# Turned probability blocks brought to their partitions by transfers over DRAM, with the value products behind the next queries

### Which function is being tuned?

```python
h_q = (x @ w_q.T).reshape(b, lq, H, DH)
h_k = (key_value_states @ w_k.T).reshape(b, lk, H, DH)
h_v = (key_value_states @ w_v.T).reshape(b, lk, H, DH)
score = jnp.einsum('bqhd,bkhd->bhqk', h_q, h_k)
score = score + position_bias[None]
m = attention_mask[:, None]
score = jnp.where(m, score, -jnp.inf)
score = jax.nn.softmax(score, axis=-1)
score = jnp.where(m, score, 0.0)
attn = jnp.einsum('bhqk,bkhd->bqhd', score, h_v).reshape(b, lq, H * DH)
out = attn @ w_out.T
return hidden_states + out
```

### What was edited?

After the block transpose of a quarter, SyncE stores the blocks in four transfers (one for each strip of 32 partitions, 64 KB each, in pieces of 512 bytes) to a DRAM scratch `turned`, waits until all four have landed, and loads the scratch in one transfer of 256 KB into `pt`, with 2 KB for each partition. The twelve ScalarE copies and the four VectorE transposes go. `pt` has its columns in another order, which TensorE reads as pieces of 32 columns. On TensorE the value products stand behind the queries of the next quarter, on ScalarE the copy of the queries ahead of that of the head output. On SyncE one load of weights moves from the first to the second quarter of a group. The last four quarters keep their turning on TensorE. The round trip is issued ahead of the other loads of the same turn of SyncE's loop.

```diff
--- before.py
+++ after.py
@@ -83,7 +83,7 @@
 
 
 def decoder_layer(nc, x, ctx_t, mask, conv_w, conv_b, wq, wk, wv, bq, bk, bv, wo, bo, proj_w, proj_b,
-                  pos, lnw, xq, xk, xv, xo, aw, bw, br, out, keys):
+                  pos, lnw, xq, xk, xv, xo, aw, bw, br, out, keys, turned):
     with ExitStack() as ctx:
         def sb(name, shape, dt=F32):
             return ctx.enter_context(nc.sbuf_tensor(name, shape, dt))
@@ -175,7 +175,8 @@
         h1 = [pt[:, 0, :], pt[:, 1, :], qt[:, :], kt_[:, :]]
 
         turned_in = blocks[:, :].rearrange("p (j b k) -> p j b k", j=P // SQ, b=HB)
-        pt_b = pt[:, 0, :].rearrange("p (b q) -> p b q", b=HB)
+        pt_i = pt[:, 0, :].rearrange("p (i x) -> p i x", i=P // SQ)
+        pt_b = pt[:, 0, :].rearrange("p (i b k) -> p b i k", i=P // SQ, b=HB)
 
         ones = causal
         colsum = hb[0][:, 0:P + E]
@@ -231,7 +232,7 @@
         kt_ld = [sem("kt_ld0"), sem("kt_ld1")]
         xs_mm, xs_max, xs_exp, xs_rcp, xs_norm, bm_rdy = (
             sem("xs_mm"), sem("xs_max"), sem("xs_exp"), sem("xs_rcp"), sem("xs_norm"), sem("bm_rdy"))
-        xb_rdy, xp_own = sem("xb_rdy"), sem("xp_own")
+        xb_rdy, xt_st, xp_ld = sem("xb_rdy"), sem("xt_st"), sem("xp_ld")
         xt_mm, xp_sb, xpv_mm, xo_hi, xo_lo, xo_mm, xo_add = (
             sem("xt_mm"), sem("xp_sb"), sem("xpv_mm"), sem("xo_hi"), sem("xo_lo"), sem("xo_mm"), sem("xo_add"))
 
@@ -378,6 +379,19 @@
                 src = xw[m][bass.ds((g + 1) * GROUP + h, 1), :, :].rearrange("a p c -> (a p) c")
                 sp.dma_start(ring[:, slot_of(pos), :], src).then_inc(w_ld[slot_of(pos)], 16)
 
+            def turned_blocks(c):
+
+
+                sp.wait_ge(xb_rdy, c + 1)
+                if not isinstance(c, int) or c:
+                    sp.wait_ge(xpv_mm, c)
+                for i in range(P // SQ):
+                    t = slice(i * SQ, (i + 1) * SQ)
+                    sp.dma_start(turned[:, :, i, :].rearrange("j r x -> r j x"),
+                                 turned_in[t, :, :, :].rearrange("r j b k -> r j (b k)")).then_inc(xt_st, 16)
+                sp.wait_ge(xt_st, 64 * c + 64)
+                sp.dma_start(pt_i[:, :, :], turned.rearrange("j r i x -> (j r) i x")).then_inc(xp_ld, 16)
+
             def next_key(g, q):
 
                 sp.wait_ge(xs_mm, 8 * g + q)
@@ -386,9 +400,12 @@
             with sp.Fori(0, GROUPS - 1) as g:
                 for q in range(1, 9):
                     next_key(g, q)
+                    turned_blocks(8 * g + q - 1)
                     if q == 1:
-                        for j in range(GROUP):
+                        for j in range(GROUP - 1):
                             group_load(g, j)
+                    if q == 2:
+                        group_load(g, GROUP - 1)
                     if q > GROUP:
                         h = q - GROUP - 1
                         sp.wait_ge(bm_rdy, 8 * g + GROUP + h + 1)
@@ -404,6 +421,8 @@
                         group_load(g, 11)
             for q in range(1, 7):
                 next_key(GROUPS - 1, q)
+                if q <= GROUP:
+                    turned_blocks(8 * (GROUPS - 1) + q - 1)
 
             for b in range(B):
                 sp.wait_ge(f_add, b + 1)
@@ -784,21 +803,12 @@
 
             def quarter(c, q, back, tail=False):
                 probabilities(c)
+                queries(c + 1)
                 if back:
                     head_hi_out(c - 1)
-                queries(c + 1)
                 if not tail:
                     if isinstance(c, int) and c == 0:
-                        act.wait_ge(k_mm, made("S4", KP - 1))
                         act.wait_ge(k_dv, joined("C12", KP - 1))
-                        act.wait_ge(k_st["C21"], 16 * KP)
-                    act.wait_ge(xb_rdy, c + 1)
-                    for i in range(P // SQ):
-                        for j in range(P // SQ):
-                            if i != j:
-                                ins = nc.scalar.copy(pt_b[j * SQ:(j + 1) * SQ, :, i * SQ:(i + 1) * SQ],
-                                                     turned_in[i * SQ:(i + 1) * SQ, j, :, :])
-                    ins.then_inc(xp_sb, 1)
                     act.wait_ge(xv_mm, c + 5)
                     u = (q // GROUP + 1) % 2
                     nc.scalar.copy(vals[:, u, q % GROUP, :], J1[:, :]).then_inc(xv_sb, 1)
@@ -1173,7 +1183,7 @@
                     if isinstance(c, int) and c > END:
                         dve.wait_ge(xt_mm, c - END)
                     elif not isinstance(c, int) or c:
-                        dve.wait_ge(xp_own, c)
+                        dve.wait_ge(xb_rdy, c)
                     nc.vector.memset(scratch[:], 0.0)
                     for b in range(HB):
                         nc.vector.tensor_tensor_reduce(
@@ -1196,21 +1206,14 @@
                     dve.wait_ge(xo_hi, c)
                     nc.vector.tensor_tensor(r_o[:, 1, :], TX[:, :], r_o[:, 0, :].bitcast(F32), ALU.subtract)\
                         .then_inc(xo_lo, 1)
-                if turn:
-                    own_blocks()
 
             def turn_blocks(c):
 
 
                 dve.wait_ge(xs_norm, c + 1)
+                if not isinstance(c, int) or c:
+                    dve.wait_ge(xt_st, 64 * c)
                 nc.vector.transpose(turned_in, scb.rearrange("p b (j k) -> p j b k", k=SQ)).then_inc(xb_rdy, 1)
-
-            def own_blocks():
-
-                for i in range(P // SQ):
-                    t = slice(i * SQ, (i + 1) * SQ)
-                    ins = nc.vector.transpose(pt_b[t, :, t], scb[t, :, t])
-                ins.then_inc(xp_own, 1)
 
             def add_out(c, n, first=0, end=HB):
 
@@ -1610,26 +1613,23 @@
 
                 at = PER_GROUP * g + G0 + PER_GROUP * (q // 8)
                 def values_out():
-                    pe.wait_ge(xp_sb, c)
-                    pe.wait_ge(xp_own, c)
+                    pe.wait_ge(xp_ld, 16 * c)
                     if isinstance(c, int) and c == 1:
                         pe.wait_ge(k_dv, joined("C12", KP - 1))
                     for b in range(HB):
                         t = slice(b * P, (b + 1) * P)
-                        ins = nc.tensor.matmul(TX[:, t], vals[:, np_, b, hp * P:(hp + 1) * P], pt[:, 0, t],
+                        ins = nc.tensor.matmul(TX[:, t], vals[:, np_, b, hp * P:(hp + 1) * P], pt_b[:, b, :, :],
                                                start=True, stop=True)
                     ins.then_inc(xpv_mm, 1)
 
                 scores(g, q)
                 first = isinstance(c, int) and c < 2
-                if back and not first:
-                    values_out()
                 if n_next == 0:
                     pe.wait_ge(w_lo, PER_GROUP * g + G0 + PER_GROUP * ((q + 1) // 8) + SLOT["q"][h_next] + 1)
                 if first:
                     pe.wait_ge(k_dv, joined("u3", KP - 1))
                 queries(J0, h_next, n_next)
-                if back and first:
+                if back:
                     values_out()
                 pe.wait_ge(xv_sb, c + 4)
                 if not tail:
@@ -1702,7 +1702,7 @@
 
             def value_products(c):
                 hp, n = c % GROUP, c // GROUP % 2
-                pe.wait_ge(xp_sb, c + 1)
+                pe.wait_ge(xp_sb, c - END + 1)
                 for b in range(HB):
                     t = slice(b * P, (b + 1) * P)
                     ins = nc.tensor.matmul(TX[:, t], vals[:, n, b, hp * P:(hp + 1) * P], pt[:, 0, t],
@@ -1835,6 +1835,7 @@
         args.append(nc.dram_tensor(f"in_{name}", v.shape, _mybir.dt.from_np(v.dtype), kind="ExternalInput").ap())
     args.append(nc.dram_tensor("out_x", (B, P, D), _mybir.dt.float32, kind="ExternalOutput").ap())
     args.append(nc.dram_tensor("keys", (2 * XH, P, HALF), _mybir.dt.float32).ap())
+    args.append(nc.dram_tensor("turned", (P // SQ, SQ, P // SQ, P), _mybir.dt.float32).ap())
     decoder_layer(nc, *args)
     r = _run(nc, [arrays], core_ids=[0])
     return r.results[0]["out_x"]
```

### What did one profiled run look like?

One profiled execution on the slowest core, in us unless ns is written; L12 is line 12 of the kernel. 1 busy time (PEld: TensorE's weight loads), 2 busy tenths in 40 slices (PEclk: granted clock), 3 DMA queues, 4 the chain that ended last, 5 costly groups with the idle time before them and its releaser, 6 DMA issues.

```text
span 1025.1 us, 17532 instructions
## 1 busy us (share of the span) xinstructions
PE 995.6 (97%) x5372; PEld 835.4 (81%) x5372; DVE 705.5 (69%) x2216; ACT 603.6 (59%) x1939; POOL 231.1 (23%) x217
## 2 busy tenths in 40 slices
PE   7998998899999999999999999999999999999988
PEld 6877776788787878888888888888888888888876
DVE  7338888799898756665765755756765855856456
ACT  3128777433444366666766767676676766667531
POOL 2604514636475101101010110101011010111100
PEclk9999999999999999999999999999999999999999
DMA  8101101344354433212311421321321221310102
GB/s 263 62 21 42 53 11 43 113 164 145 134 185 165 149 111 104 80 43 65 98 54 42 109 64 41 110 64 41 89 75 51 87 76 41 97 48 30 32 1 82
DMA packets 52597, 84.20 MB, mean 82 GB/s; under 512 B 7232, under 2 KB 14400, under 8 KB 52544
## 3 DMA queue, kind: packets, MB, share of 16 engines
q1 hardware_dynamic: 49680, 82.33, 25.3%
q10 hardware_dynamic: 2864, 1.22, 0.5%
HBM read 64.65 MB, written 18.87 MB: 81 GB/s over the span
## 4 chain that ended last, share of the span: by engine, by line
PE 85%; DVE 6%; POOL 3%; ACT 3%; issue 2%; DMA 0%; SPq 0%; DVEq 0%; POOLq 0%; ACTq 0%
PE bank L1357 23%; PE bank L1358 22%; PE bank L1359 22%; PE bank L1601 5%; PE bank L1619 5%; PE bank L1451 2%; POOL acc L526 1%; PE bank L1490 1%; ACT sc L665 1%; PE bank L1460 1%; POOL sc L532 1%; PE bank L1695 1%; PE bank L1681 1%; DMA acc<-in_x 0%; DVE vals L1093 0%
## 5 line engine op out<-in xcount | busy, mean ns | idle before, releaser
L799 ACT COPY pt<-blocks 32x128 f32<-32x128 f32 x720 | 213.5, 297 | 14.2 <-DVE blocks L1206 5.2
L448 POOL TENSOR_TENSOR bm<-maskb,pb 128x512 f32<-128x512 bf16 x64 | 75.5, 1180 | 556.1 <-DVE nmx L1179 556.1
L770 ACT ACTIVATE sc<-sc,nmx 128x128 f32<-128x128 f32 x256 | 99.8, 391 | 116.9 <-DVE nmx L1179 116.9
L1179 DVE CUSTOM_DVE_ANT_0 sc<-bank,bm 128x128 f32<-128x128 f32 x256 | 58.9, 286 | 77.2 <-issue 77.1
L1357 PE MATMUL bank<-r_q,r_o 128*128 128x512 f32 x256 | 102.1, 399 | 5.5 <-DVE r_o L1197 5.5
L1357 PE MATMUL bank<-r_x,r_a 128*128 128x512 f32 x256 | 105.1, 411 | 0.0
L1358 PE MATMUL bank<-r_q,r_o 128*128 128x512 f32 x256 | 100.6, 393 | 0.0
L1359 PE MATMUL bank<-r_q,r_o 128*128 128x512 f32 x256 | 100.6, 393 | 0.0
L1358 PE MATMUL bank<-r_x,r_a 128*128 128x512 f32 x256 | 99.9, 390 | 0.0
L1359 PE MATMUL bank<-r_x,r_a 128*128 128x512 f32 x256 | 99.9, 390 | 0.0
L1357 PE MATMUL bank<-r_q,r_c 128*128 128x512 f32 x256 | 99.8, 390 | 0.0
(11 more groups left out here) (227 smaller groups left out, 2329.3 us busy)
## 6 DMA issues: line engine op xcount, KB each, us to landing
ring<-in_xv SPq DMA_DIRECT2D x32, 256.0 KB, 2.7
ring<-in_xk SPq DMA_DIRECT2D x32, 256.0 KB, 2.9
kt<-keys SPq DMA_DIRECT2D x32, 256.0 KB, 2.7
ring<-in_xq SPq DMA_DIRECT2D x32, 256.0 KB, 3.8
ring<-in_xo SPq DMA_DIRECT2D x32, 256.0 KB, 3.7
kt_b<-keys SPq DMA_DIRECT2D x32, 256.0 KB, 2.7
ring<-in_ctx_t SPq DMA_DIRECT2D x16, 256.0 KB, 2.9
keys<-sc SPq DMA_DIRECT2D x16, 256.0 KB, 2.4
```

Of the source, the lines that this page charges most:

```text
L448: nc.gpsimd.tensor_tensor(bm[:, q % 2, :, :], maskb[:, HB * n:HB * n + HB, :], pb[:, h, :].unsqueeze(1).broadcast_to((P, HB, P)), ALU.add)\
L770: nc.scalar.activation(t, t, ACT.Exp, scale=-1.0, bias=nmx[:, 0, b:b + 1], accum_out=sums[:, 0, b:b + 1]).then_inc(xs_exp, 1)
L799: ins = nc.scalar.copy(pt_b[j * SQ:(j + 1) * SQ, :, i * SQ:(i + 1) * SQ], turned_in[i * SQ:(i + 1) * SQ, j, :, :])
L1179: nc.vector.tensor_tensor_reduce(scb[:, b, :], SX[:, b * P:(b + 1) * P], bm[:, q % 2, b, :], -1.0, BIG, ALU.add, ALU.min, nmx[:, 0, b:b + ...
```

### How fast was the old version?

| What | Before |
| --- | --- |
| Time, median of 3 runs | 1027.39 us (1024.88 to 1027.54) |
| Profiled execution: time, span | 1027.01 us, 1025.1 us |
| Granted TensorE clock, mean | 0.993 |
| TensorE (PE) busy | 995.6 us (97%) |
| VectorE (DVE) busy | 705.5 us (69%) |
| ScalarE (ACT) busy | 603.6 us (59%) |
| ScalarE copies of turned blocks | 720, 213.5 us, 297 ns each |
| VectorE transposes of the diagonal blocks | 240, 71.3 us, 297 ns each |
| Starts of the scores of four quarters | 710.95, 720.91, 730.87, 740.83 us |
| Stores of 256 KB to the scratch of the keys, from issue to landing | 2.0 to 2.4 us |
| Loads of the position bias, 64 KB, from issue to landing | 2.3 us |

### What was predicted before the run?

The prediction took TensorE to bound the kernel in the changed stage; stalls of about 4.5 us in each of seven groups, 31 us, were its only added term, for 1058 us, range 1040 to 1082.

### Did it help?

Run time went up by 5.6%.

With the change the kernel takes 1083.24 us (median of 4 runs, 1082.26 to 1085.47) against 1026.94 us before (median of 4). The ratio is 1.0555, with a 95% interval of 1.0534 to 1.0575: 56 us slower. The profiled execution spans 1082.2 us, against 1025.1.

The account below looks back on a forecast made before the run.

Parts of the forecast that it names:

- the order of issue on SyncE: In one quarter of eight, weight loads issued behind the round trip at about 731.0 instead of 723.32, next softmax 738.2 instead of 732.3.
- The bound and the removed work: Stage of the change: TensorE bounds; removed ScalarE copies and VectorE transposes are off the path, giving back at most some 3 us.
- The round trip fits in its slack: After the block transpose: stores, wait and load back take about 6.4 us, ending 1.5 us before the value products are due.
- The idle time per group: At the output products, TensorE stalls about 4.5 us in each of seven groups with a next one, 31 us.
- Nothing else on TensorE changes length.: Apart from the stalls at the output products, all work on TensorE was claimed to keep its length; no time added.

### Why was the prediction wrong?

**The main cause is the order of issue on SyncE.** In one quarter of eight, in each of seven groups, the loads of the next weights stand behind the round trip (four stores of the turned blocks to DRAM, a wait until they have landed, a load back), and with them the softmax and the output products come late. With those loads ahead of the round trip and all else as changed, the kernel took 1033.85 us instead of 1083.24. With nothing but late loads added to the kernel before, it took 1063.6 us instead of 1026.3. The forecast named this cause, and the direction was right.

**The bound and the removed work: right.** The forecast had TensorE as the limit, and put the work that was removed (208.7 us of ScalarE time and 66.7 us of VectorE time) off the path. Its removal bought nothing: even with the loads put back in order the kernel is 7.5 us slower than before.

**The round trip fits in its slack: right in the steady part, missed at the start of the stage.** Forecast 6.4 us from the end of the block transpose to the landing of the blocks, with 1.5 us to spare; measured, in the quarter looked at, 5.7 us (760.16 to about 765.9), with the value products at 767.99. But in the first two quarters of the stage TensorE waited for the turned blocks 3.70 and 3.06 us, where the kernel before had one wait of 2.47 us, and these two quarters became 6.3 us longer: 4.3 us of waiting, and 2 us mostly of slower products behind the waits. This was not in the sum. The first two quarters of the stage, after the change:

```profile
366.83 0.36 SPq L347 DMA_DIRECT2D kt<-keys  x1
367.29 1.86 SPq L390 DMA_DIRECT2D turned<-blocks  x4
372.10 0.34 SPq L393 DMA_DIRECT2D pt<-turned  x1
372.74 9.85 SPq L380 DMA_DIRECT2D ring<-in_xv  x3
...
373.07 0.71 DVE L1216 STREAM_TRANSPOSE blocks<-sc 128x512 f32<-128x512 f32 x1
...
374.72 1.16 PE L1621 MATMUL bank<-pt,vals 128*128 128x128 f32 x8 [3.70 <-DMA pt<-turned]
...
382.78 0.33 SPq L347 DMA_DIRECT2D kt_b<-keys  x1
383.21 1.80 SPq L390 DMA_DIRECT2D turned<-blocks  x4
...
389.65 1.93 PE L1621 MATMUL bank<-pt,vals 128*128 128x128 f32 x8 [3.06 <-DMA pt<-turned]
```

In the first, the stores went out behind six transfers of 256 KB issued since 364.23, and the load back only 4.8 us after the first store instead of 3.1. In the second, three weight loads held SyncE from 372.74 to 382.59, the last of them until a buffer of the ring was free, while the next blocks were ready at 373.78: the same blocking, the other way round. These two causes are read from the trace, and no run undid them.

**The idle time per group: right.** Forecast a stall of TensorE at the output products of 4.5 us in each of seven groups, 31 us; measured 3.7 to 4.9 us, 31.5 us in all.

**The step that failed: "Nothing else on TensorE changes length."** Idle time has a price of its own here. Behind a wait of 4.78 us, the granted clock was 0.50, the lower of the two levels (1.2 of 2.4 GHz), and twelve products took 5.26 us instead of 2.7. The seven quarters with a stall are together 47.5 us longer; less 31.5 us of waiting this leaves 16 us of slower products, about 14 of them the clock, and 0.8 us more in the quarters behind them. It is shown by filling the stall with 18 more products in each group: the clock stayed at 1.00, and the kernel got 10.7 us faster (1072.52) with more work. The kernel before with late loads alone shows it with no transfers in the stretch: 4.41 us for the twelve products at a clock of 0.61, after 3.3 us idle. The kernel before itself shows it once, at the start of the stage: behind a wait of 2.47 us the twelve products take 4.38 us, at a clock of 0.62. So the price of a stall could be read before the change was made. First the row of the first of the twelve, then their stretch (its last three figures are the granted clock, the share of the transfer engines and GB/s):

```profile
377.87 0.76 PE L1357 MATMUL bank<-r_q,r_o 128*128 128x512 f32 x1 [2.47 <-DVE r_o L1197]
...
377.87:382.25 4.38, 4.38 (x12) 3.50 (x13) 1.06 (x5) 4.23 (x13) 0.00 (x0) 0.62 0.00 0
```

The Trainium skill, page "TensorE: Matmul & The Clock Gate", Part 1 ("The HAM clock gate"), says that the throttled state is the default and activity releases it, with 1.2 GHz as the effective clock while throttled. The trace agrees: the granted clock is 0.50 behind the idle time of 4.78 us and 1.00 again within the next quarter.

**The rest.** An ordinary quarter is 10.007 us instead of 9.96, 2.7 us in 57. The new order of the products alone accounts for 0.01 us of the 0.05. The remaining 0.04 us came with the turned blocks read in pieces of 32 columns and with the transfers, which no run separated; nearly all of it lies in the twelve products right behind the value products (2.85 us, with the new order alone 2.82).

So the forecast of 1058 us held the idle time and left out 17 us of slower products (about 15 of them the clock), 6.3 us at the start and 2.7 us in the ordinary quarters: 31 + 17 + 6.3 + 2.7 = 57. Its upper end, 1082, was 1.2 us too low.

### What carries over to other kernels?

A queue that issues transfers in program order makes a store, a wait for it and a load back into a wait for everything behind it: before a round trip is put there, look for the load in the same turn that is used soonest, and issue it first. When a stall is forecast on TensorE, add the products that run at the lower clock behind it; here they added about half of the idle time again, and a stall in the trace of the kernel before had the price on show. And work taken from engines that are not the bound gives back nothing, while the path that replaces it may cross one that is.

### What did the runs show of the hardware?

- Idle time of 3.3 to 4.9 us on TensorE ahead of the output products was followed by twelve products at a mean granted clock of 0.50 to 0.66, in 4.2 to 5.3 us instead of 2.7; the longest idle time (4.94 us) was not followed by the lowest clock (0.66), and 2.47 us in the kernel before were followed by 0.62. In the quarters filled with more products, where 0 to 0.9 us of idle time was left, the clock stayed at 1.00. The fall can come after the work has begun again: behind 3.70 us of idle time at the start of the stage the products ran at 1.00 from 374.72 to 376.17 us, and at 0.50 from 376.57 to 379.13.
- Four stores of 64 KB in pieces of 512 bytes took 1.8 us to issue and 1.8 us each to land, and the load back 2.6 us; from the first issue to the landing of the load it was 5.7 us. With 31 MB more traffic and the loads in order, a quarter took 10.01 us instead of 9.96.
- SyncE's loads went out only when the wait ahead of them had ended: at 764.37 behind the stores' landing, 4.2 us after the transpose. The Trainium skill, page "DMA: Bandwidth & Descriptors", section "Anatomy of one DMA — SWDGE (gpsimd) path", says that the DMA engines do not wait on semaphores and that any such wait happens on the issuing sequencer before dispatch. The section is on transfers issued by GpSimd; the trace agrees for those of SyncE, as the load back (763.29) and all behind it are issued only when the stores have landed.
